# A graph-attention block: TensorE's head loop written out, three buffers of split values, two banks per evacuation

### What is the reference?

```python
h = jnp.maximum(_layernorm(x), 0.0)                   # x: 2048 x 512
seq = (h @ W_seq).reshape(N, H, DH)                   # 16 heads of 32
scores = leaky_relu(score1[:, :, None] + score2[:, None, :], 0.2)   # seq with a1, a2
attn = softmax(scores + (1.0 - adj)[None] * -65500.0, axis=-1)      # adj: 2048 x 2048, 0 or 1
hidden = einsum('hij,jhd->ihd', attn, seq).reshape(N, D_IN)
x = x + elu(hidden @ W_out + b_out)
h = jnp.maximum(_layernorm(x), 0.0)
support_q = quant(relu(quant(h) @ quant(weight)))     # 4-bit levels
x = x + (adj @ support_q) * scales
```

### What does the change do?

TensorE's loop over pairs of heads becomes straight code for sixteen heads, with constants in its waits. The high and low halves of the values go to three buffers (head modulo 3) where there were two, and the unsplit values have one buffer where there were two; the room comes out of the unsplit values' former second buffer. ScalarE's evacuation of head h waits for TensorE to have finished head h - 3, not h - 2. The eight PSUM banks are one tensor, and VectorE sums two banks with an instruction, four times a head instead of eight; TensorE waits for a pair of banks. For head 0 the split moves ahead of the second halves of the mask rows.

```diff
-        vtmp = sb("vtmp", [P, 2, 2, NT, C], F32)
+        vwork = sb("vwork", [P, VPART // 2], F32)
-        vparts = vstore[:, 0:VPART].rearrange("p (w t n) -> p w t n", w=2, t=NT)
-        vsplit = vstore[:, 0:VPART].rearrange("p (w t a l c) -> p w l a t c", w=2, t=NT, a=2, l=2)
+        VHEAD = VPART // 2
+        vtmp = vwork[:, 0:VHEAD // 2].rearrange("p (a t c) -> p a t c", a=2, t=NT)
+        vhome = [vwork[:, VHEAD // 2:VHEAD].bitcast(F16), vstore[:, 0:VHEAD], vstore[:, VHEAD:VPART]]
+        vparts = [v.rearrange("p (t n) -> p t n", t=NT) for v in vhome]
+        vsplit = [v.rearrange("p (t a l c) -> p l a t c", t=NT, a=2, l=2) for v in vhome]
...
             def values_high(h):
                 act.wait_ge(value_made, h + 1)
-                if h >= 2:
-                    act.wait_ge(mask_free, h * UG + UG)
-                act.activation(vsplit[:, h % 2, 0], vtmp[:, h % 2], ACT.Copy).then_inc(value_high, 1)
+                if h >= 3:
+                    act.wait_ge(mask_free, RING + (h - 2) * UG)
+                act.activation(vsplit[h % 3][:, 0], vtmp, ACT.Copy).then_inc(value_high, 1)
...
             for g in range(1, UG):
                 act_rows(0, g, 0, HN)
+                if g == 1:
+                    values_high(0)
             act.wait_ge(s1row_in[0], 32)
             for g in range(UG):
                 act_rows(0, g, HN, N)
-                if g == 0:
-                    values_high(0)
-                if g == 2:
+                if g == 1:
                     values_high(1)
...
-            def evacuate(h, banks):
-                for b in banks:
-                    if b < NB - 1:
-                        dve.wait_ge(bank_full, h * (NB - 1) + (b + 1))
-                    else:
-                        dve.wait_ge(mask_free, h * UG + (UG + RING))
-                    dve.tensor_reduce(sums[:, h % 2, QB * b:QB * (b + 1)].rearrange("p t a c -> p (t a) c"),
-                                      bank[b][:, 0:QB * HC].rearrange("p (k l c) -> p k c l", k=QB * 2, l=2),
-                                      AX_X, ALU.add).then_inc(evac_done, 1)
+            def evacuate(h, pair):
+                if pair < NP - 1:
+                    dve.wait_ge(bank_full, h * (NP - 1) + (pair + 1))
+                else:
+                    dve.wait_ge(mask_free, h * UG + (UG + RING))
+                parts = banks[:, 2 * pair:2 * pair + 2, 0:QB * HC].rearrange("p b (k l c) -> p b k c l", k=QB * 2, l=2)
+                dve.tensor_reduce(sums[:, h % 2, 2 * QB * pair:2 * QB * (pair + 1)].rearrange(
+                                      "p (b t) a c -> p b (t a) c", b=2),
+                                  parts, AX_X, ALU.add).then_inc(evac_done, 1)
...
             def values_product(h):
+                if h >= 1:
+                    dve.wait_ge(staged, h)
...
             for g in range(1, UG):
                 own_rows(0, g, 0, HN)
+            values_low(0)
             values_product(1)
             dve.wait_ge(s1row_in[0], 32)
             for g in range(UG):
                 own_rows(0, g, HN, N)
                 adjacency(0, g)
-                if g == 0:
-                    values_low(0)
...
                 own_rows(h, 2, 0, N)
-                evacuate(h - 1, (0, 1))
+                evacuate(h - 1, 0)
                 adjacency(h, 2)
-                evacuate(h - 1, (2, 3))
+                evacuate(h - 1, 1)
                 dve.wait_ge(mask_free, h * UG + 4)
                 own_rows(h, 3, 0, N)
-                evacuate(h - 1, (4, 5, 6, 7))
+                evacuate(h - 1, 2)
+                evacuate(h - 1, 3)
...
-            with pe.Fori(0, H // 2) as body:
-                for w in range(2):
-                    head = body * 2 + w
-                    for g in range(UG):
...
+            for head in range(H):
+                for g in range(UG):
+                    pe.wait_ge(masks_ready, head * UG + (g + 1))
+                    if g == 0:
+                        pe.wait_ge(staged, head + 1)
+                    for it in range(NT):
+                        b, q = it // QB, it % QB
+                        if g == 0 and q == 0 and b % 2 == 0:
+                            pe.wait_ge(evac_done, head * NP + (b // 2 + 1))
+                        if it == 0 or g == 0 and q == 0:
+                            settled(pe)
...
+                        if g == UG - 1 and q == QB - 1 and b % 2 == 1 and b < NB - 1:
+                            ins.then_inc(bank_full, 1)
+                    ins.then_inc(mask_free, 1)
```

More of the change, by code:

```diff
@@ L41, in gat_block_kernel @@
     NB = 8
+    NP = NB // 2
     QB = NT // NB
@@ L125, in gat_block_kernel @@
         wseq16 = carve(KC * WA).bitcast(F16).rearrange("p (c l n) -> p c l n", c=KC, l=2)
-        hT = vtmp[:].rearrange("p w a t c -> p (w a t c)")[:, 0:HB * D].bitcast(F16).rearrange(
+        hT = vwork[:, 0:HB * D].bitcast(F16).rearrange(
             "p (b l c n) -> p b l c n", b=HB, l=2, c=KC)
@@ L150, in gat_block_kernel @@
         outs = s1flat[:, 0:4 * D].rearrange("p (b n) -> p b n", b=4)
-        bank = [ctx.enter_context(nc.psum_tensor(f"bank{i}", [P, 512], F32)) for i in range(8)]
-        bank16 = [b[:].bitcast(F16).rearrange("p (t n) -> p t n", t=8) for b in bank]
+        banks = ctx.enter_context(nc.psum_tensor("banks", [P, 8, 512], F32))
+        bank = [banks[:, i, :] for i in range(8)]
+        bank16 = [b.bitcast(F16).rearrange("p (t n) -> p t n", t=8) for b in bank]
         def pc(name):
@@ L528, in _ @@
                         act.wait_ge(sup_ready, u - 1)
-                    act.activation(us[:, u % 2, :], bank[6 + u % 2][:], ACT.Relu, scale=pc("sup_scale")).then_inc(us_ready, 1)
+                    act.activation(us[:, u % 2, :], bank[6 + u % 2], ACT.Relu, scale=pc("sup_scale")).then_inc(us_ready, 1)
                 u = t - 8
@@ L623, in _ @@
                     dve.wait_ge(seqp_ready, u + 1)
-                    dve.tensor_scalar(seqh[:, u].rearrange("p h d -> p (h d)"), bank[2 + u % 2][:], pc("ws_back"), None,
+                    dve.tensor_scalar(seqh[:, u].rearrange("p h d -> p (h d)"), bank[2 + u % 2], pc("ws_back"), None,
                                       ALU.mult).then_inc(seq_done, 1)
@@ L657, in _ @@
                     split_score_columns()
-            dve.sem_inc(evac_done, NB)
+            dve.sem_inc(evac_done, NP)
             s1 = s12[:, :, 0:H]
@@ L720, in adjacency @@
                                   ).then_inc(masks_ready, 1)
-            def evacuate(h, banks):
-                for b in banks:
-                    if b < NB - 1:
-                        dve.wait_ge(bank_full, h * (NB - 1) + (b + 1))
-                    else:
-                        dve.wait_ge(mask_free, h * UG + (UG + RING))
-                    dve.tensor_reduce(sums[:, h % 2, QB * b:QB * (b + 1)].rearrange("p t a c -> p (t a) c"),
-                                      bank[b][:, 0:QB * HC].rearrange("p (k l c) -> p k c l", k=QB * 2, l=2),
-                                      AX_X, ALU.add).then_inc(evac_done, 1)
+            def evacuate(h, pair):
[7 more added lines that the diff above has]
+                                  parts, AX_X, ALU.add).then_inc(evac_done, 1)
             def scale_negative(h, a, b):
-                dve.wait_ge(evac_done, h * NB + b // QB + NB)
+                dve.wait_ge(evac_done, h * NP + b // (2 * QB) + NP)
                 dve.tensor_tensor(sums[:, h % 2, a:b, 1], sums[:, h % 2, a:b, 1],
@@ L752, in values_product @@
             def values_product(h):
-                dve.tensor_copy(vtmp[:, h % 2, :, :, DH], denab[:, :, :, h])
-                dve.tensor_tensor(vtmp[:, h % 2, :, :, 0:DH], seqh[:, :, h, :].unsqueeze(1).to_broadcast([P, 2, NT, DH]),
+                if h >= 1:
+                    dve.wait_ge(staged, h)
+                dve.tensor_copy(vtmp[:, :, :, DH], denab[:, :, :, h])
+                dve.tensor_tensor(vtmp[:, :, :, 0:DH], seqh[:, :, h, :].unsqueeze(1).to_broadcast([P, 2, NT, DH]),
                                   expab[:, :, :, h].unsqueeze(3).to_broadcast([P, 2, NT, DH]), ALU.mult).then_inc(value_made, 1)
@@ L760, in values_low @@
                 dve.wait_ge(value_high, h + 1)
-                dve.tensor_tensor(vsplit[:, h % 2, 1], vtmp[:, h % 2], vsplit[:, h % 2, 0], ALU.subtract).then_inc(staged, 1)
+                dve.tensor_tensor(vsplit[h % 3][:, 1], vtmp, vsplit[h % 3][:, 0], ALU.subtract).then_inc(staged, 1)
             dve.wait_ge(vals_ready, 2)
@@ L822, in _ @@
             for f in range(2):
-                evacuate(H - 1, range(f * NB // 2, (f + 1) * NB // 2))
+                for pair in range(f * NP // 2, (f + 1) * NP // 2):
+                    evacuate(H - 1, pair)
                 a, b = f * NT // 2, (f + 1) * NT // 2
@@ L847, in _ @@
                         dve.wait_ge(e_ready, u - 1)
-                    dve.scalar_tensor_tensor(zs[:, u % 2, :], bank[2 + u % 2][:], pc("z_back"), brow[:], ALU.mult, ALU.add
```

(33 more changed lines are left out.)

### Where does the old version spend its time?

The page is one execution under the profiler, slowest core; times in us unless marked ns, Lnnn a source line. Parts: engine busy times, 40 slices in busy tenths (PEclk is TensorE's granted clock), DMA queues, the critical chain, the costliest instruction groups (busy, mean ns, idle before and its releaser), DMA issues.

```text
span 673.0 us, 21717 instructions
## 1 busy us (share of the span) xinstructions
PE 574.6 (85%) x9669; PEld 481.7 (72%) x9669; DVE 538.2 (80%) x711; ACT 503.9 (75%) x397; POOL 105.5 (16%) x179
## 2 busy tenths in 40 slices
PE   0269995299799899899899799799899889999998
PEld 0236563299799899899899799799799744444443
DVE  2799997689987989998988989988988459996312
ACT  3469987998896998997997998987990257886100
POOL 1455650200000000000010050000000145542000
PEclk9999998599999999999999999899899989999999
DMA  7367851311011010311011011011006000000222
GB/s 246 130 216 248 292 222 49 127 64 65 4 65 54 17 65 5 126 65 65 4 65 66 3 66 66 3 67 65 3 4 249 4 1 2 1 1 1 94 79 78
DMA packets 14681, 51.31 MB, mean 76 GB/s; under 512 B 2289, under 2 KB 2545, under 8 KB 10609
## 3 DMA queue, kind: packets, MB, share of 16 engines
q1 hardware_dynamic: 14576, 49.72, 20.5%
HBM read 45.39 MB, written 4.33 MB: 74 GB/s over the span
## 4 chain that ended last, share of the span: by engine, by line
PE 43%; ACT 24%; DVE 20%; issue 10%; POOL 2%; DMA 1%; SPq 0%; DVEq 0%; ACTq 0%; POOLq 0%
ACT region L449 21%; PE bank L964 18%; PE bank L966 9%; PE bank L979 8%; DVE region L719 4%; PE bank L933 3%; DVE vstore L868 2%; DVE region L836 1%; DVE lnst L838 1%; DVE region L848 1%; DVE sums L729 1%; PE bank L1030 1%; DVE region L606 1%; DMA region<-in_L_gnn_W_seq 1%; PE bank L921 1%
## 5 line engine op out<-in xcount | busy, mean ns | idle before, releaser
L964 PE MATMUL bank<-vstore,region 128*128 128x132 f16 x4096 | 373.8, 223 | 46.5 <-DVE vstore L761 19.0
L964 PEld LDWEIGHTS bank<-vstore,region 128*128 128x128 fp8e4 x4096 | 370.0, 98 | 48.3 <-issue 48.3
L966 PE MATMUL bank<-vstore,adjT 128*128 128x66 f16 x4096 | 373.3, 194 | 0.4 <-issue 0.4
L966 PEld LDWEIGHTS bank<-vstore,adjT 128*128 128x128 fp8e4 x4096 | 367.8, 99 | 0.6 <-issue 0.6
L449 ACT ACTIVATE region<-s1row,tmps 128x2048 fp8e4<-128x2048 f32 (+1 forms) x184 | 333.9, 1899 | 0.0
L719 DVE TENSOR_TENSOR region<-region,adjT 128x2048 uint32<-128x2048 uint32 x64 | 146.5, 2289 | 35.9 <-ACT region L449 35.6
L606 DVE TENSOR_SCALAR region<-s1row,tmpn 128x2048 uint8<-128x2048 f32 (+1 forms) x84 | 100.0, 1210 | 0.0
L729 DVE TENSOR_REDUCE sums<-bank 128x132 f32<-128x264 f32 x128 | 48.2, 425 | 16.9 <-PE bank L966 16.9
L979 PE MATMUL bank<-region,adjT 128*128 128x512 f16 x256 | 56.1, 379 | 0.0
L979 PEld LDWEIGHTS bank<-region,adjT 128*128 128x128 fp8e4 x256 | 25.0, 98 | 30.2
L1030 PE MATMUL bank<-wout,region 128*128 128x512 f16 x192 | 46.6, 395 | 0.0
(11 more groups left out here) (133 smaller groups left out, 581.1 us busy)
## 6 DMA issues: line engine op xcount, KB each, us to landing
region<-in_adj SPq DMA_DIRECT2D x16, 1024.0 KB, 5.2
s1row<-s_rows SPq DMA_DIRECT2D x15, 1024.0 KB, 4.8
region<-in_x SPq DMA_DIRECT2D x16, 256.0 KB, 3.0
region<-in_x SPq DMA_DIRECT2D x4, 1024.0 KB, 10.2
out_x<-s1row SPq DMA_DIRECT2D x16, 256.0 KB, 2.0
region<-in_L_gnn_W_seq SPq DMA_DIRECT2D x1, 1024.0 KB, 7.0
s1row<-s_rows SPq DMA_DIRECT2D x2, 512.0 KB, 3.9
vstore<-in_L_gnn_W_out SPq DMA_DIRECT2D x1, 1024.0 KB, 8.6
```

The source lines that it names most:

```text
L964: pe.matmul(bank[b][:, q * HC:(q + 1) * HC], masks[:, w * UG + g, jt, tile], vparts[:, w, key, :], start=key == 0 and q == 0, stop=False, ...
L966: ins = pe.matmul(bank[b][:, q * HC + HC // 2:(q + 1) * HC], adjT8[:, key, tile], vparts[:, w, key, HC // 2:HC], start=False, stop=key == ...
```

### What were the times without the change?

| | before |
|---|---|
| time, median | 669.53 us |
| profiled execution: time, span | 674.82 us, 673.0 us |
| TensorE matmul busy | 574.6 us (85%) |
| TensorE weight load busy | 481.7 us (72%) |
| VectorE busy | 538.2 us (80%) |
| ScalarE busy | 503.9 us (75%) |
| attention matmuls, first to last start | 130.6 to 532.6 us |
| instruction queue, moved | 1.47 MB |

### What happened to the run time?

The edit saved 4.6% of the run time.

The changed kernel took 640.77 us (median of four, 639.04 to 643.15) against 670.5 us for the kernel before: a ratio of 0.9544, 95% interval 0.9463 to 0.9625. The profiled execution took 640.09 us, with a span of 638.2 us where the kernel before had 673.0.

What follows compares the result with a forecast made beforehand. The prediction took a ring of waits in the attention heads as the limit, with no engine full. Heads at 23.3 us instead of 25.1 save 29 us, head 0's earlier split about one: 640 us, range 629 to 655.

Steps and rivals of the forecast that it cites:

- ring of waits: Attention heads: ScalarE's evacuation waits for TensorE, then mask rows, AND and sums follow before TensorE restarts; about 25 us a head.
- The step that failed: Attention heads: the ring idles TensorE 3.15 us per loop pass; the third buffer opens it; straight code has nothing special between passes.
- the 3.15 us: TensorE's idle time once per loop pass in the heads, 25.70 - 22.55, put down to the waits through ScalarE.
- The sum: Sixteen heads at 23.3 us instead of 25.1 save 29 us, the earlier split about one: 640 us.
- the floor: TensorE's work in the attention heads at full clock: 22.55 us a head, 45.1 us a pair against 50.2.
- 23.3 us expected: Time per attention head after the change, instead of 25.1 us, allowing for close engines, sums and output-weight work; saves 29 us.
- The earlier split of the first head: At head 0, splitting the values earlier was to save about one microsecond.
- The clock: Behind TensorE's pause the granted clock is 0.93; about as many matmuls take 24.45 us instead of 22.55, another 1.9 us.
- The sums of two banks: VectorE's eight sums of 0.43 us a head become four, saving an estimated half a microsecond.
- The other side: Pause is code arriving: straight code pays 3.15 us at sixteen heads, not eight passes; 25 us more, about 695 us; slower 0.04.

Runs made afterwards that it cites:

- the slower variant: Changed kernel with the loop over pairs of heads back, third buffer kept and values copied by a transfer to one of two buffers: 679.71 us, ratio 1.0127 to the kernel before.

### Why was the prediction right in its time and wrong in its mechanism?

**The main cause.** TensorE's head loop lost time in two ways that hid each other, and only removing both pays. One is the loop: TensorE stopped for about 3 us at the start of each further pass over two heads. The other is a ring of waits: with two value buffers ScalarE waits for TensorE before it evacuates a head's values, so masks and sums come late and TensorE waits for them. Times, and ratios to the kernel before; each ratio is to the runs of the kernel before that went with it (their medians are 670.5, 675.38 and 671.35 us), so the ratios compare better than the times. Straight code is the loop written out:

| | ScalarE waits for TensorE (two buffers) | third buffer |
|---|---|---|
| loop over pairs | 670.5 us, 1 | 679.7 us, 1.013 (values copied by a transfer) |
| straight code | 662.3 us, 0.981 | 640.8 us, 0.954 (641.9 us, 0.957, with the same copy) |

With the third buffer in place the loop cost 37.8 us (679.71 against 641.88, both with the copy), 5.4 us for each of seven pass starts. Its parts are in the traces. TensorE's waits in the heads, without the first, come to 20.8 + 7.1 + 3.9 = 31.8 us against 5.0 us in straight code: 21.1 us at the pass starts themselves, 8.0 us in eleven shorter pauses inside the passes, before which TensorE waited for nothing that the profile shows (0.5 us in straight code), and 2.7 us of late sums (4.5 us in straight code). Its matmuls were busy for 575.2 us against 564.4, because the clock behind some pauses was lower. That makes 26.8 + 10.8 = 37.6 us. The shorter pauses are also why this kernel was 1.3% slower than the kernel before, where they come to 2.8 us; why there are more of them is open, and the transfer may have a part in it, though in straight code the copy cost nothing that shows. The other loss is the ring through ScalarE: with two buffers and no loop, TensorE waited 24.4 us for late sums (19 waits of at most 1.6 us), and with the third buffer 4 to 5 us. In straight code the buffer brought 662.32 - 640.70 = 21.6 us, both with single-bank sums.

**Why they hid each other.** At one pass start of the kernel before, VectorE's sums of banks 2 and 3 ended at 332.75 us, 2.5 us after TensorE's last matmul of the old pass, and still before TensorE resumed at 333.45. The pause of the pass covered the lateness of the sums. Without the loop the lateness shows; without the ring the pause stays, since the first two banks, which TensorE needs first, had been summed before the old pass ended.

**The step that failed.** The prediction said that the limit is a ring of waits, that the ring makes TensorE idle once per loop pass (25.70 - 22.55 = 3.15 us), that the third buffer opens it, and that without the loop nothing special happens between passes. With the ring open and the loop kept, TensorE paused 2.82 to 3.37 us at all seven pass starts, and the kernel took 679.71 us, 1.3% more than the kernel before. So the 3.15 us were the loop's and not the ring's. The chain of waits had led there: it went through the last event that the profile knew, two sums, and those were not what TensorE waited for. A ring of two-buffer waits is the same at every head; a pause at every second head alone, where the loop turns, should have raised the question. The ring was real and cost some 22 us once the loop was gone, but it was no part of the 3.15 us.

**The sum.** It came out because it was made from TensorE's busy time and not from the ring: 22.55 us a head at full clock as the floor, 23.3 us expected, 23.1 measured. That is in part luck: the saving was credited to the third buffer, which in the loop of pairs made the kernel 1.3% slower, and it came only because the change took the loop out as well. The floor is nearly reached: a stretch of 45.2 us in the middle of the changed kernel's heads, as long as two heads, is busy throughout, where 45.1 us for two heads was reckoned. Of the 8.5 us left over the floor (369.3 - 16 x 22.55), 5.1 us are waits, of which 4.7 us are four waits for sums, two at the second head and one each at the third and the seventh, where VectorE's program puts work on the output weights just before; 1.7 us are the first head's own, whose first 4 us had a granted clock of 0.56. The earlier split of the first head, reckoned at about one microsecond, shows no such gain: TensorE's wait before that head was 18.7 us with it and 18.9 us in the straight code without it. It was not tried alone.

**The clock.** The prediction put 1.9 us on the lower clock behind one pause. They were read rightly from that stretch, but they don't come with every pause. In the kernel before, behind five of the seven pauses the granted clock over the next 4 us was 0.57 to 0.66, a mixture of the two levels (1.2 and 2.4 GHz), and behind the two others, of 3.17 and 3.04 us, it was 1.00. In all, matmul busy time fell from 574.6 to 565.6 us with the change.

**The sums of two banks** cost 0.70 us each instead of 0.425 for one bank, and put back to single banks, with the rest of the change kept, they gave the same time (640.70 us). VectorE was 6.0 us less busy with them, 0.4 us a head where half a microsecond had been estimated. It waits 0.8 us a head for TensorE in front of the first sum, so the gain falls into a wait.

**The other side.** The prediction's way to a slower kernel was that the pause is code arriving and that straight code would pay it at each head, about 695 us. Straight code paid it at none. That the pause is code arriving fits the traces. In the 4 us around one pass start of the kernel before (330 to 334 us) the instruction queues moved three packets (packets, MB, share of 16 engines' time), and over the whole run 1.47 MB with the loop of pairs and 1.26 MB without:

```profile
q8 instruction: 2, 0.03, 4.0%
q14 instruction: 1, 0.01, 0.7%
```

One order of events stands at all fifteen pass starts of the three kernels with a loop (seven, seven, and one with passes of six heads). A 16 KB packet of q8, an instruction queue, began 0.1 to 0.4 us after the old pass's last matmul and took 0.9 to 1.4 us; TensorE resumed 1.7 to 2.1 us after its end, and the next packet began within 0.9 us of that. At the head starts inside a pass the next packet began 0.9 us or more after the old head's last matmul, and in the changed kernel anywhere from 0.3 to 7.4 us after it. The Trainium skill, "Runtime: NRT & Kernel Launch", section "Instruction fetch mechanics", says that instructions are fetched ahead in sequence only and that a taken branch whose target isn't in the pages at hand stops the engine for a fetch; the traces agree in where the pauses stand (at each pass start, not where the loop is left) and in the packet at each. TensorE's waits with computed counts are no rival: they stand at the second head of a pass too, and no such pause does. But no run here changed the fetch alone, so this last step, from the loop to the fetch, rests on the order of events and is not shown by an experiment.

### What carries over to other kernels?

When an engine pauses only where its loop turns, and what it waits for was ready before, the pause is the loop's: compare the releaser's end with the engine's last instruction before believing the name in the chain. Two losses in one place can cover each other, so that each change alone brings little or even costs time; here the straight code alone saved 1.9%, the third buffer alone cost 1.3%, and both together saved 4.6%. The busiest engine's work at full clock gives a floor for the time, whichever wait was to blame; it is reached only when all the waits go, and straight code with two buffers stayed some 22 us above the changed kernel.

### What did the runs show of the hardware?

A pass start of TensorE's loop cost about 3 us of idle time (2.82 to 3.51 us) for bodies of two heads (some 1,000 matmuls), and 5.4 us in all in the kernel with the third buffer, with shorter pauses inside the passes and the lower clock counted in. One start with a body of six heads cost 3.08 us of idle time and 4.2 us over the heads, with no lower clock behind it. Leaving the loop cost nothing that shows. At each of the fifteen starts a 16 KB packet of the instruction queue began 0.1 to 0.4 us into the pause, and TensorE resumed 1.7 to 2.1 us after the packet's end.

In the first 4 us behind pauses of nearly the same length the granted clock was 0.50 to 0.66 in some places and 1.00 in others: it was lower behind five of the seven pauses in the kernel before and in the slower variant alike.
